# Scale and product of a last normalisation moved into PSUM, pieces divided anew between four engines

## The chip, the cores and the metric

The program runs on the eight cores of one Trainium2 chip. Each core has five engines with queues of their own: PE (TensorE, matrix multiplication), DVE (VectorE), ACT (ScalarE), POOL (GpSimd) and SP, which here only issues DMAs. SBUF is the working memory with 128 partitions, PSUM the small memory into which PE writes; here it is used as two halves of four banks with 512 fp32 columns each. All engines but SP read and write SBUF; PE, DVE and ACT work on PSUM. The metric is the device time of the slowest core in microseconds.

## The reference

For x of shape (32, 256, 56, 56), fp32:

```
y     = conv 3x3 of x, each channel by itself (padding 1)
y     = relu(batchnorm1(y))
q     = proj_w (64x256) y + proj_b            for every pixel
dist2 = |q - prototype_e|^2                   for 4 prototypes
w     = softmax_e(-|gamma| dist2)
mixed = sum_e w_e * (expert_w_e (256x256) y)
out   = relu(batchnorm2(mixed) + x)
```

Both batch normalisations take mean and variance over all images and pixels of the batch, so `out` can be begun only when `mixed` is there for every pixel. The second one is, for every channel, `mixed * scale + shift`.

## The kernel before

**Stages.** Every core computes the convolution for all channels and stores it in device memory, then goes over all 784 tiles of 128 pixels again and computes the mixture for its own 32 of the 256 output channels. The mixture (128 partitions x 784 tiles x 32 channels, fp32) stays in SBUF (`mixed`, or `mixture` by tiles). The tiles are worked off in 99 units (`UNITS`, mostly of eight tiles). SP loads the convolution of unit u+3 when PE is done with unit u, and lays other transfers between these loads. Then DVE finishes the statistics, and L715 to L730 make scale and shift of the second normalisation (`aff2`, two rows of 32 values, the same on all partitions).

**Last stage.** The mixture is cut into 16 pieces of 49 tiles, 1568 columns each. A piece is finished in one of two ways.

- The ten pieces of `OTHER_PIECES`: DVE multiplies the piece by the scale in place (L799), POOL adds the shift to the piece of x in place (L552), DVE adds the two (L824), ACT takes the relu in place (L625).
- The six pieces of `PE_PIECES`: DVE multiplies by the scale (L799), PE adds up the scaled piece, the piece of x and the shift in PSUM, as products with an identity matrix (L501, L502) and with ones (L504, the shift in three bf16 terms); ACT takes the relu from PSUM to SBUF in two instructions, one bank (L631) and three banks (L632). The pieces alternate between the halves of PSUM.

SP stores the pieces in order 0 to 15 (L402). The three bf16 terms of the shift are made by DVE in L808 to L814, behind the first two products.

**Order.** Every engine works through its queue in program order; waits on semaphores hold up whatever is queued behind. DVE's order of products is written out in `SCALE_ORDER`: the products run ahead of the sums. POOL begins its additions when the shift is there.

**Places for x.** There are 14 places for pieces of x. Five in `resid` are loaded during the mixture stage (`OWN_AT`: behind the loads after units 40, 48, 56, 64 and 72), four in `ring` when the last unit is done, five at the end of `arena` when the statistics are done (`aggregated`). Pieces 14 and 15 use the places of 0 and 1 again, and are loaded behind the stores of pieces 0 and 1.

Of the kernel before, what the change touches and what calls it, by code (L numbers as in the profile page):

```python
# [26 lines left out]
ALU = mybir.AluOpType  # L27
ACT = mybir.ActivationFunctionType
# [6 lines left out]
OWN = COUT // CORES  # L35
P = 128
# [75 lines left out]
FLUSHES = 16  # L112
# [32 lines left out]
def build(nc, x, x_last_row, x_last_col, taps, term_masks, taps_place, bn1s, bn1b, proj, projT, projb, protoT, gamma,  # L145
# [8 lines left out]
    with ctx:  # L154
# [3 lines left out]
        def sem(name):  # L158
            return ctx.enter_context(nc.semaphore(name))
# [129 lines left out]
        x_res_in = [sem(f"x_own_loaded{i}") for i in range(X_PLACES)]  # L289
        shifted, scaled, summed, out_ready = sem("x_shifted"), sem("mixture_scaled"), sem("summed"), sem("out_ready")  # L290
        ident_cleared, ident_ready, pe_summed, shift_ready = sem("identity_cleared"), sem("identity_ready"), sem("summed_by_pe"), sem("shift_terms_ready")
# [35 lines left out]
        def _(sp):  # L327
# [72 lines left out]
            for i in range(PIECES):  # L400
                sp.wait_ge(out_ready, i + 1)
# [7 lines left out]
        def _(pe):  # L409
# [81 lines left out]
            for k, i in enumerate(PE_PIECES):  # L491
                pe.wait_ge(x_res_in[i % X_PLACES], 16 * (i // X_PLACES + 1))
                pe.wait_ge(scaled, SCALE_ORDER.index(i) + 1)
                pe.wait_ge(shift_ready, 1)
                if k >= 2:
                    pe.wait_ge(out_ready, PE_PIECES[k - 2] + 1)
                first = 0
                for bank, n in enumerate(BANK_TILES):
                    there = psum[k % 2][:, bank * BANK:bank * BANK + n * OWN]
                    at = i * PIECE_TILES + first  # L500
                    nc.tensor.matmul(there, ident[:, :], mixed[:, at * OWN:(at + n) * OWN], start=True, stop=False)  # L501
                    nc.tensor.matmul(there, ident[:, :], x_res(i)[:, first:first + n].rearrange("p t o -> p (t o)"),  # L502
                                     start=False, stop=False)
# [3 lines left out]
                done.then_inc(pe_summed, 1)  # L507

        @block.gpsimd
        def _(pool):  # L510
# [37 lines left out]
            pool.wait_ge(norm_ready, 2)  # L548
            for i in OTHER_PIECES:
                pool.wait_ge(x_res_in[i % X_PLACES], 16 * (i // X_PLACES + 1))  # L550
                own = x_res(i)
                nc.gpsimd.tensor_tensor(own, own, aff2[:, 1, :].unsqueeze(1).broadcast_to([P, PIECE_TILES, OWN]),  # L552
                                        ALU.add).then_inc(shifted, 1)

        @block.scalar
        def _(act):
# [63 lines left out]

            for i in range(PIECES):
                if i not in PE_PIECES:
                    act.wait_ge(summed, OTHER_PIECES.index(i) + 1)
                    piece = mixed[:, i * PIECE:(i + 1) * PIECE]
                    nc.scalar.activation(piece, piece, ACT.Relu).then_inc(out_ready, 1)  # L625
                    continue
                k = PE_PIECES.index(i)
                act.wait_ge(pe_summed, k + 1)
                split = i * PIECE + BANK_TILES[0] * OWN
                rest = BANK_TILES[1] * OWN  # L630
                nc.scalar.activation(mixed[:, i * PIECE:split], psum[k % 2][:, 0:BANK_TILES[0] * OWN], ACT.Relu)  # L631
                nc.scalar.activation(mixed[:, split:(i + 1) * PIECE].rearrange("p (j q) -> p j q", q=rest),  # L632
                                     psum[k % 2][:, BANK:].rearrange("p (j q) -> p j q", q=BANK)[:, :, 0:rest],
                                     ACT.Relu).then_inc(out_ready, 1)

        @block.vector
        def _(dve):
# [157 lines left out]


            def scale(i):
                piece = mixture[:, i * PIECE_TILES:(i + 1) * PIECE_TILES, :]
                nc.vector.tensor_tensor(piece, piece, aff2[:, 0, :].unsqueeze(1).broadcast_to([P, PIECE_TILES, OWN]),  # L799
                                        ALU.mult).then_inc(scaled, 1)  # L800

            dve.wait_ge(norm_ready, 2)
            to_scale = list(SCALE_ORDER)
            scale(to_scale.pop(0))
            scale(to_scale.pop(0))

# [9 lines left out]
            for k, i in enumerate(OTHER_PIECES):  # L816

                ahead = OTHER_PIECES[min(k + 1, len(OTHER_PIECES) - 1)]
                while ahead in to_scale:
                    scale(to_scale.pop(0))  # L820
                dve.wait_ge(scaled, SCALE_ORDER.index(i) + 1)
                dve.wait_ge(shifted, k + 1)
                piece = mixture[:, i * PIECE_TILES:(i + 1) * PIECE_TILES, :]
                nc.vector.tensor_tensor(piece, piece, x_res(i), ALU.add).then_inc(summed, 1)  # L824

# [79 lines left out]
```

## Time and profile before

| what | us |
|---|---|
| three runs: median (lowest to highest) | 1326.24 (1323.84 to 1327.62) |
| the profiled execution: time | 1324.84 |
| its span on the slowest core, core 4 | 1323.0 |
| spans of the eight cores | 1304.8 to 1323.0 |
| DVE busy in the span | 1032.9 |
| PE busy in the span | 1019.7 |
| ACT busy in the span | 715.9 |
| POOL busy in the span | 585.4 |

All views are of core 4. Its times count from its first instruction. The busy shares are means over stages with different limits: POOL is idle through the whole mixture stage and works again in the last stage only, so what matters here is read from the timeline after 1239 us. An instruction that waits for access to its operands counts as busy in these views: its row only gets longer.

### The profile page before, as it was taken

How to read it: one execution, taken by the hardware profiler on the slowest of the kernel's cores; microseconds unless marked ns; L12 is line 12 of the kernel's file. 1: busy time of each engine (PE TensorE's matmuls, PEld its weight loads, DVE VectorE, ACT ScalarE, POOL GpSimd, SP SyncE). 2: the span in 40 equal slices, each digit the busy share in tenths (PEclk: the TensorE clock that was granted, in tenths of full speed). 3: DMA queues.
4: the chain of work that ended last, by engine and by line, in shares of the span. 5: the costliest groups of instructions: out<-in, count | busy, mean ns of one | idle time of the engine just before them, and what ended most of it. 6: DMA issues, size and time to landing. Idle time of an engine off the chain costs nothing.

```text
span 1323.0 us, 18136 instructions; the slowest of 8 cores (1304.8 to 1323.0 us)
## 1 busy us (share of the span) xinstructions
PE 1019.7 (77%) x6344; PEld 743.5 (56%) x6344; DVE 1032.9 (78%) x2060; ACT 715.9 (54%) x744; POOL 585.4 (44%) x532
## 2 busy tenths in 40 slices
PE   3677767666676766666669999989999999989065
PEld 1223323222333322332259999979999889989033
DVE  7777777677777777777848888898888888788997
ACT  3456555555655555655545665545665455655024
POOL 7778877778888777887800000000000000000567
PEclk9888888888988898998879999999999999999578
DMA  6999999999999999999868888856666655554538
GB/s 170 327 304 309 322 310 303 289 304 313 320 319 318 305 317 313 316 328 304 315 209 264 267 271 272 270 171 209 230 207 212 216 184 195 197 181 128 219 103 334
DMA packets 110361, 345.44 MB, mean 261 GB/s; under 512 B 35712, under 2 KB 55360, under 8 KB 102080
## 3 DMA queue, kind: packets, MB, share of 16 engines
q1 hardware_dynamic: 97616, 338.66, 77.7%
q0 software_dynamic: 8192, 4.81, 1.8%
q10 hardware_dynamic: 4464, 0.83, 0.3%
q8 instruction: 51, 0.84, 0.3%
q14 instruction: 38, 0.31, 0.1%
HBM read 228.56 MB, written 115.61 MB: 260 GB/s over the span
## 4 chain that ended last, share of the span: by engine, by line
PE 42%; DMA 32%; DVE 9%; POOL 8%; issue 3%; ACT 2%; POOLq 2%; SPq 2%; ACTq 0%; DVEq 0%
PE psum L479 32%; DMA taps_x_kept_then_mixture<-in_x 31%; PE psum L447 9%; POOL taps_x_kept_then_mixture L527 5%; DVE stats L753 2%; POOLq L154 2%; DVE taps_x_kept_then_mixture L776 1%; POOL taps_x_kept_then_mixture L552 1%; POOL ept_and_stats_then_x_own L552 1%; DVE q_norm L767 1%; POOL n_conv_then_y_then_x_own L552 1%; DVE taps_x_kept_then_mixture L782 1%; ACT n_conv_then_y_then_x_own L600 1%; DMA n_conv_then_y_then_x_own<-conv_scratch 1%; ACT n_conv_then_y_then_x_own L581 1%
## 5 line engine op out<-in xcount | busy, mean ns | idle before, releaser
L447 PE MATMUL psum<-taps_x_kept_then_mixture 128*64 128x392 f32 x2048 | 435.0, 575 | 206.3 <-POOL taps_x_kept_then_mixture L527 124.5
L479 PE MATMUL psum<-xperts_projection_linear,n_conv_then_y_then_x_own 128*128 128x196 f32 x3136 | 527.3, 331 | 23.4 <-ACT n_conv_then_y_then_x_own L600 23.4
L479 PEld LDWEIGHTS psum<-xperts_projection_linear,n_conv_then_y_then_x_own 128*128 128x128 f32 x3136 | 522.5, 191 | 27.9 <-ACT n_conv_then_y_then_x_own L600 23.4
L447 PEld LDWEIGHTS psum<-taps_x_kept_then_mixture 128*64 128x64 f32 x2048 | 185.2, 155 | 415.2 <-issue 331.4
L527 POOL COPY taps_x_kept_then_mixture<-taps_x_kept_then_mixture 16x1344 f32<-16x1344 f32 x128 | 323.8, 2529 | 123.2 <-DMA taps_x_kept_then_mixture<-in_x 122.3
L667 DVE COPY taps_x_kept_then_mixture<-taps_x_kept_then_mixture 32x2688 f32<-32x2688 f32 x128 | 202.8, 1585 | 150.2 <-DMA taps_x_kept_then_mixture<-in_x 149.9
L552 POOL TENSOR_TENSOR ept_and_stats_then_x_own<-ept_and_stats_then_x_own,affine 128x1568 f32<-128x1568 f32 x4 | 38.2, 9575 | 584.9 <-DVE affine L730 572.2
L561 ACT ACTIVATE taps_x_kept_then_mixture<-taps_x_kept_then_mixture 16x1344 f32<-16x1344 f32 x128 | 169.1, 1321 | 200.6 <-DMA taps_x_kept_then_mixture<-in_x 200.5
L705 DVE BATCH_NORM_STATS2 ept_and_stats_then_x_own<-n_conv_then_y_then_x_own 128x6 f32<-128x392 f32 x512 | 252.4, 556 | 10.3 <-ACT n_conv_then_y_then_x_own L581 6.3
L600 ACT ACTIVATE n_conv_then_y_then_x_own<-n_conv_then_y_then_x_own,affine 128x1024 f32<-128x1024 f32 (+1 forms) x198 | 231.9, 1218 | 6.5 <-DMA n_conv_then_y_then_x_own<-conv_scratch 6.5
L581 ACT ACTIVATE n_conv_then_y_then_x_own<-psum 128x1568 f32<-128x1568 f32 x128 | 188.8, 1475 | 54.2 <-PE psum L447 45.9
L308 POOL DMA_DIRECT2D taps_x_kept_then_mixture<-in_x x256 | 152.2, 599 | 3.4 <-issue 3.4
L614 ACT ACTIVATE exps<-distance_beyond_nearest,gamma_signs 128x32 f32<-128x32 f32 (+1 forms) x99 | 31.8, 321 | 184.7 <-DVE distance_beyond_nearest L771 184.7
L776 DVE TENSOR_TENSOR taps_x_kept_then_mixture<-psum,gates 128x1024 f32<-128x1024 f32 (+1 forms) x99 | 120.2, 1214 | 3.4
L611 ACT ACTIVATE taps_x_kept_then_mixture<-psum 128x512 f32<-128x512 f32 (+1 forms) x99 | 58.4, 590 | 49.1 <-PE psum L479 49.1
L782 DVE TENSOR_TENSOR taps_x_kept_then_mixture<-taps_x_kept_then_mixture 128x512 f32<-128x512 f32 (+1 forms) x99 | 67.7, 684 | 2.9
L767 DVE TENSOR_REDUCE q_norm<-taps_x_kept_then_mixture 128x8 f32<-128x512 f32 (+1 forms) x99 | 66.3, 670 | 0.0
L765 DVE TENSOR_TENSOR distances<-psum,constant_of_distance 128x32 f32<-128x32 f32 (+1 forms) x99 | 18.9, 191 | 42.3 <-ACT taps_x_kept_then_mixture L611 41.7
L773 DVE TENSOR_REDUCE exp_total<-exps 128x8 f32<-128x32 f32 (+1 forms) x99 | 18.4, 186 | 38.7 <-ACT exps L614 38.7
L501 PE MATMUL psum<-taps_x_kept_then_mixture,identity 128*128 128x384 f32 (+1 forms) x48 | 22.8, 559 | 31.6 <-DVE shift_in_terms L814 24.5
L625 ACT ACTIVATE taps_x_kept_then_mixture<-taps_x_kept_then_mixture 128x1568 f32<-128x1568 f32 x10 | 15.1, 1511 | 58.0 <-DVE taps_x_kept_then_mixture L824 58.0
L783 DVE TENSOR_TENSOR taps_x_kept_then_mixture<-taps_x_kept_then_mixture 128x256 f32<-128x256 f32 (+1 forms) x99 | 41.8, 422 | 3.4
(109 smaller groups left out, 460.6 us busy)
## 6 DMA issues: line engine op xcount, KB each, us to landing
taps_x_kept_then_mixture<-in_x SPq DMA_DIRECT2D x128, 784.0 KB, 13.6
conv_scratch<-n_conv_then_y_then_x_own SPq DMA_DIRECT2D x128, 688.0 KB, 13.5
n_conv_then_y_then_x_own<-conv_scratch SPq DMA_DIRECT2D x85, 1024.0 KB, 6.3
out<-taps_x_kept_then_mixture SPq DMA_DIRECT2D x16, 784.0 KB, 5.0
n_conv_then_y_then_x_own<-conv_of_last_columns SPq DMA_DIRECT2D x12, 1024.0 KB, 5.4
conv_of_last_columns<-taps_x_kept_then_mixture SPq DMA_DIRECT2D x11, 768.0 KB, 8.8
ept_and_stats_then_x_own<-in_x_own SPq DMA_DIRECT2D x7, 784.0 KB, 6.7
taps_x_kept_then_mixture<-in_x POOLq DMA_DIRECT2D x256, 18.0 KB, 6.6
```

The source lines that it names most:

```text
L308: queue.dma_start(x_rows[CORNER_AT:QUAD:CORNER_STEP, s, h * GRID:(h + 1) * GRID - 1, 0:GRID_ROW - N], x[p, CORNER_FROM:len(TOP), h].rearra ...
L447: done = nc.tensor.matmul(psum[p % 2][h * POS:(h + 1) * POS, j * BANK:j * BANK + SUB], taps_at[:, block % 2, 2 * (p % BLOCK_PAIRS) + h, :] ...
L479: done = nc.tensor.matmul(unit_psum(u)[:, t, 0:COLUMNS], y[:, u % CV_SLOTS, g, t * P:(t + 1) * P], weights[:, g, :], start=g == 0, stop=g ...
L527: nc.gpsimd.tensor_copy(x_ring[BELOW_AT:BELOW_AT + len(TOP), p % X_SLOTS, 1, 0:DOWN], x_ring[BASE_AT:BASE_AT + len(TOP), p % X_SLOTS, 1, G ...
L561: nc.scalar.activation(x_ring[BELOW_AT:BELOW_AT + len(TOP), p % X_SLOTS, 0, 0:DOWN], x_ring[BASE_AT:BASE_AT + len(TOP), p % X_SLOTS, 0, GR ...
L581: nc.scalar.activation(stage[:, p % STAGE_SLOTS].rearrange("p (j q) -> p j q", q=SUB), psum[p % 2][:, :].rearrange("p (j q) -> p j q", q=B ...
L600: nc.scalar.activation(here, here, ACT.Relu, bias=aff1[:, 1, g:g + 1], scale=aff1[:, 0, g:g + 1]).then_inc(y_ready, 1)
L667: nc.vector.tensor_copy(x_rows[BESIDE_AT:P, s, :, 0:GRID_ROW - N], x_rows[BASE_AT:BASE_AT + QUAD, s, :, N:]).then_inc(beside_copied, 1)
L705: done = nc.vector.bn_stats(st1[:, p % STAGE_SLOTS, 6 * j:6 * (j + 1)], stage[:, p % STAGE_SLOTS, j * SUB:(j + 1) * SUB])
L767: nc.vector.tensor_reduce(out=q_norm[:, 0:n], in_=squares[:, 0:n], axis=AX.X, op=ALU.add).then_inc(summed_q, 1)
L776: nc.vector.tensor_tensor(prod[:, 0:n], here[:, :, 0:EXPERT_COLS].rearrange("p t (e o) -> p t e o", e=E), gates[:, 0:n].unsqueeze(3).broad ...
L782: step(nc.vector.tensor_tensor(prod[:, 0:n, 0:E // 2], prod[:, 0:n, 0:E // 2], prod[:, 0:n, E // 2:], ALU.add))
```

## The change

The division is now nine pieces by DVE, POOL and ACT, and seven by PE: 1, 3, 5, 7, 9, 11 and 14. The scale is copied into the last 32 columns of PSUM's second half (`scale_again`), and DVE's products read it there. For the nine pieces the product is no longer written in place but into the same half of PSUM (`scaled_piece`), and the sum reads it from there, with x from SBUF; the next product waits for the sum. The products of the PE pieces still go to SBUF; DVE makes five of them and POOL two (pieces 11 and 14), between its additions. All PE pieces use PSUM's first half; PE and ACT hand it over in two parts of two banks. ACT and SP follow `OUT_ORDER`, and the semaphores of the two kinds of pieces are separate. Ten pieces of x instead of five are loaded during the mixture stage, behind units 36, 42, ..., 90, and the four in `ring` after the last unit; nothing waits for the statistics any more.

```
-OWN_AT = [2 * FLUSHES + 8 * (i + 1) for i in range(R_SLOTS)]
+EARLY = R_SLOTS + LATE_SLOTS
+OWN_AT = [2 * FLUSHES + 6 * i + 4 for i in range(EARLY)]
-PE_PIECES = (2, 4, 6, 9, 11, 14)
+PE_PIECES = [1, 3, 5, 7, 9, 11, 14]
+POOL_SCALES = PE_PIECES[5:]
-SCALE_ORDER = [0, 2, 1, 4, 3, 6, 5, 9, 7, 8, 11, 10, 14, 12, 13, 15]
+OUT_ORDER = [0, 1, 2, 3, 4, 5, 6, 7, 8, 10, 9, 12, 11, 13, 14, 15]
...
+        scaled_piece = psum[1][:, 0:PIECE].rearrange("p (t o) -> p t o", o=OWN)
+        scale_again = psum[1][:, 4 * BANK - OWN:]
...
             sp.wait_ge(unit_done, UNITS)
-            for i in range(R_SLOTS, R_SLOTS + RING_SLOTS):
+            for i in range(EARLY, X_PLACES):
                 load_own(i)
-            sp.wait_ge(aggregated, PAIRS + 1)
-            for i in range(R_SLOTS + RING_SLOTS, X_PLACES):
-                load_own(i)
...
             for k, i in enumerate(PE_PIECES):
                 pe.wait_ge(x_res_in[i % X_PLACES], 16 * (i // X_PLACES + 1))
-                pe.wait_ge(scaled, SCALE_ORDER.index(i) + 1)
+                if i in POOL_SCALES:
+                    pe.wait_ge(scaled_pool, POOL_SCALES.index(i) + 1)
+                else:
+                    pe.wait_ge(scaled, k + 1)
                 pe.wait_ge(shift_ready, 1)
-                if k >= 2:
-                    pe.wait_ge(out_ready, PE_PIECES[k - 2] + 1)
                 first = 0
                 for bank, n in enumerate(BANK_TILES):
-                    there = psum[k % 2][:, bank * BANK:bank * BANK + n * OWN]
+                    if k >= 1 and bank == 0:
+                        pe.wait_ge(evacuated_half, k)
+                    if k >= 1 and bank == 2:
+                        pe.wait_ge(out_ready_pe, k)
+                    there = psum[0][:, bank * BANK:bank * BANK + n * OWN]
...
+            for k, i in enumerate(OTHER_PIECES):
+                shift(i)
+                if k in (5, 7):
+                    piece = mixture[:, POOL_SCALES[(k - 5) // 2] * PIECE_TILES:(POOL_SCALES[(k - 5) // 2] + 1) * PIECE_TILES, :]
+                    nc.gpsimd.tensor_tensor(piece, piece, aff2[:, 0, :].unsqueeze(1).broadcast_to([P, PIECE_TILES, OWN]),
+                                            ALU.mult).then_inc(scaled_pool, 1)
...
+                act.wait_ge(pe_summed, 2 * k + 1)
+                nc.scalar.activation(mixed[:, i * PIECE:split], psum[0][:, 0:BANK_TILES[0] * OWN], ACT.Relu)
+                nc.scalar.activation(mixed[:, split:split + rest], psum[0][:, BANK:BANK + rest], ACT.Relu).then_inc(evacuated_half, 1)
+                act.wait_ge(pe_summed, 2 * k + 2)
+                nc.scalar.activation(mixed[:, split + rest:(i + 1) * PIECE].rearrange("p (j q) -> p j q", q=rest),
+                                     psum[0][:, 2 * BANK:].rearrange("p (j q) -> p j q", q=BANK)[:, :, 0:rest],
+                                     ACT.Relu).then_inc(out_ready_pe, 1)
...
+            step(nc.vector.tensor_copy(scale_again, aff2[:, 0, :]))
+            every_tile = scale_again.unsqueeze(1).broadcast_to([P, PIECE_TILES, OWN])
...
-            scale(to_scale.pop(0))
-            scale(to_scale.pop(0))
...
-                ahead = OTHER_PIECES[min(k + 1, len(OTHER_PIECES) - 1)]
-                while ahead in to_scale:
-                    scale(to_scale.pop(0))
-                dve.wait_ge(scaled, SCALE_ORDER.index(i) + 1)
+                if k < len(PE_PIECES) - len(POOL_SCALES):
+                    scale(PE_PIECES[k])
+                step(nc.vector.tensor_tensor(scaled_piece, tiles_of(i), every_tile, ALU.mult))
                 dve.wait_ge(shifted, k + 1)
-                piece = mixture[:, i * PIECE_TILES:(i + 1) * PIECE_TILES, :]
-                nc.vector.tensor_tensor(piece, piece, x_res(i), ALU.add).then_inc(summed, 1)
+                nc.vector.tensor_tensor(tiles_of(i), scaled_piece, x_res(i), ALU.add).then_inc(summed, 1)
+                dve.wait_ge(summed, k + 1)
```

DVE's queue from the end of the normalisation, before. The row names the line, the operation, output and inputs by their names, and the output's shape; `taps_x_kept_then_mixture` is the arena that holds the mixture.

```order
L799 TENSOR_TENSOR taps_x_kept_then_mixture<-taps_x_kept_then_mixture,affine 128x1568 [waits norm_ready]
L799 TENSOR_TENSOR taps_x_kept_then_mixture<-taps_x_kept_then_mixture,affine 128x1568
L808 CAST shift_high<-affine 96x32
...
L814 CAST shift_in_terms<-shift_rest 32x416
L799 TENSOR_TENSOR taps_x_kept_then_mixture<-taps_x_kept_then_mixture,affine 128x1568
L824 TENSOR_TENSOR taps_x_kept_then_mixture<-taps_x_kept_then_mixture,kept_and_stats_then_x_own 128x1568 [waits x_shifted,mixture_scaled]
L799 TENSOR_TENSOR taps_x_kept_then_mixture<-taps_x_kept_then_mixture,affine 128x1568 x2
```

The same place in the changed kernel, where `kept_and_stats_then_x_own` is still a place of x:

```order
L827 COPY psum<-affine 128x32 [waits norm_ready]
L837 CAST shift_high<-affine 96x32 [waits vector_step_done]
...
L843 CAST shift_in_terms<-shift_rest 32x416
L834 TENSOR_TENSOR taps_x_kept_then_mixture<-taps_x_kept_then_mixture,psum 128x1568
L849 TENSOR_TENSOR psum<-taps_x_kept_then_mixture,psum 128x1568
L851 TENSOR_TENSOR taps_x_kept_then_mixture<-psum,kept_and_stats_then_x_own 128x1568 [waits x_shifted,vector_step_done]
L834 TENSOR_TENSOR taps_x_kept_then_mixture<-taps_x_kept_then_mixture,psum 128x1568 [waits summed]
```

The terms of the shift come first now, and the group of a PE product, a product into PSUM and a sum follows five times; four pairs without a PE product end the queue.

## Rows read from the trace of the kernel before

**Rows 1.** The head of the page.
```profile
span 1323.0 us, 18136 instructions; the slowest of 8 cores (1304.8 to 1323.0 us)
```
**Rows 2.** Timeline, DVE and POOL: start us, us, engine line op out<-in xcount.
```profile
1239.43 0.19 DVE L730 TENSOR_TENSOR affine<-bn_params,newton 128x32 f32<-128x32 f32 x1
1239.71 5.08 POOL L552 TENSOR_TENSOR ept_and_stats_then_x_own<-ept_and_stats_then_x_own,affine 128x1568 f32<-128x1568 f32 x1 [572.23 <-DVE affine L730]
1241.37 5.07 DVE L799 TENSOR_TENSOR taps_x_kept_then_mixture<-taps_x_kept_then_mixture,affine 128x1568 f32<-128x1568 f32 x1
1246.36 3.46 DVE L808 CAST shift_high<-affine 96x32 bf16<-96x32 f32 x1
...
1253.18 10.36 POOL L552 TENSOR_TENSOR n_conv_then_y_then_x_own<-n_conv_then_y_then_x_own,affine 128x1568 f32<-128x1568 f32 x3
1256.73 3.42 DVE L811 TENSOR_TENSOR shift_rest<-shift_rest,shift_high 96x32 f32<-96x32 f32 x1
1260.18 0.73 DVE L814 COPY shift_in_terms<-shift_high 32x416 bf16<-32x416 bf16 x2
1260.93 0.58 DVE L814 CAST shift_in_terms<-shift_rest 32x416 bf16<-32x416 f32 x1
```
**Rows 3.** Timeline of the end: POOL, DVE and ACT.
```profile
1291.18 24.72 POOL L552 TENSOR_TENSOR ept_and_stats_then_x_own<-ept_and_stats_then_x_own,affine 128x1568 f32<-128x1568 f32 x1 [12.63 <-DMA ept_and_stats_then_x_own<-in_x_own]
...
1310.76 1.78 DVE L824 TENSOR_TENSOR taps_x_kept_then_mixture<-taps_x_kept_then_mixture 128x1568 f32<-128x1568 f32 x1
...
1316.00 1.79 DVE L824 TENSOR_TENSOR taps_x_kept_then_mixture<-taps_x_kept_then_mixture,ept_and_stats_then_x_own 128x1568 f32<-128x1568 f32 x1 [3.47 <-POOL ept_and_stats_then_x_own L552]
1317.83 1.51 ACT L625 ACTIVATE taps_x_kept_then_mixture<-taps_x_kept_then_mixture 128x1568 f32<-128x1568 f32 x1 [2.32 <-DVE taps_x_kept_then_mixture L824]
```
**Rows 4.** DVE's products, L799: duration ns min/median/max, first and last start.
```profile
L799 DVE TENSOR_TENSOR taps_x_kept_then_mixture<-taps_x_kept_then_mixture,affine x16: 1776/1778/5079, 1239.7 to 1309.1; 128x1568 f32<-128x1568 f32 x16
```
**Rows 5.** DVE by shape, mixture stage: xcount | busy us, mean ns | idle before.
```profile
L776 DVE TENSOR_TENSOR taps_x_kept_then_mixture<-psum,gates 128x1024 f32<-128x1024 f32 x97 | 118.8, 1224 | 3.3
L782 DVE TENSOR_TENSOR taps_x_kept_then_mixture<-taps_x_kept_then_mixture 128x512 f32<-128x512 f32 x97 | 66.8, 689 | 2.8
```
**Rows 6.** First stage: DVE's statistics (min/median/max ns); busy time by engine.
```profile
L705 DVE BATCH_NORM_STATS2 ept_and_stats_then_x_own<-n_conv_then_y_then_x_own x512: 549/552/571, 26.2 to 668.5; 128x6 f32<-128x392 f32 x171
...
0.00:560.00 560.00, 374.64 (x2610) 164.14 (x2612) 415.75 (x661) 313.94 (x269) 437.98 (x439) 0.89 0.95 303
```
**Rows 7.** Timeline of PE: where the pieces 2, 6, 9 and 14 begin.
```profile
1261.65 1.73 PE L501 MATMUL psum<-taps_x_kept_then_mixture,identity 128*128 128x416 f32 x2 [24.48 <-DVE shift_in_terms L814]
...
1285.01 0.94 PE L501 MATMUL psum<-taps_x_kept_then_mixture,identity 128*128 128x416 f32 x2 [1.38 <-ACT taps_x_kept_then_mixture L632]
...
1291.04 0.86 PE L501 MATMUL psum<-taps_x_kept_then_mixture,identity 128*128 128x416 f32 x2
...
1303.73 0.94 PE L501 MATMUL psum<-taps_x_kept_then_mixture,identity 128*128 128x416 f32 x2 [0.23 <-ACT taps_x_kept_then_mixture L632]
```
**Rows 8.** Windows: us, PE PEld DVE ACT POOL busy (x), PEclk, DMA, GB/s.
```profile
1261.60:1270.00 8.40, 8.34 (x20) 4.29 (x20) 8.40 (x2) 0.00 (x0) 8.40 (x3) 0.74 0.00 0
1285.00:1310.00 25.00, 24.50 (x80) 13.15 (x80) 25.00 (x16) 14.09 (x14) 18.82 (x1) 1.00 0.92 341
```
**Rows 9.** ACT's two instructions for a PE piece: xcount | busy us, mean ns.
```profile
L632 ACT ACTIVATE taps_x_kept_then_mixture<-psum 128x1152 f32<-128x1152 f32 x6 | 6.7, 1122 | 0.0
L631 ACT ACTIVATE taps_x_kept_then_mixture<-psum 128x416 f32<-128x416 f32 x6 | 3.0, 498 | 0.0
```
**Rows 10.** Timeline of SP's issues: loads of units (L371), of x (L376).
```profile
709.32 5.83 SPq L371 DMA_DIRECT2D n_conv_then_y_then_x_own<-conv_scratch  x2
...
719.94 5.82 SPq L371 DMA_DIRECT2D n_conv_then_y_then_x_own<-conv_scratch  x2
...
903.17 0.60 SPq L376 DMA_DIRECT2D ept_and_stats_then_x_own<-in_x_own  x1
907.92 37.66 SPq L371 DMA_DIRECT2D n_conv_then_y_then_x_own<-conv_scratch  x8
```

More of the change, by code:

```diff
@@ L289, in build @@
         x_res_in = [sem(f"x_own_loaded{i}") for i in range(X_PLACES)]
-        shifted, scaled, summed, out_ready = sem("x_shifted"), sem("mixture_scaled"), sem("summed"), sem("out_ready")
+        shifted, scaled, scaled_pool, summed = sem("x_shifted"), sem("mixture_scaled"), sem("mixture_scaled_by_pool"), sem("summed")
+        out_ready, out_ready_pe = sem("out_ready"), sem("out_ready_of_pe_pieces")
+        evacuated_half = sem("first_half_of_pe_piece_evacuated")
         ident_cleared, ident_ready, pe_summed, shift_ready = sem("identity_cleared"), sem("identity_ready"), sem("summed_by_pe"), sem("shift_terms_ready")
@@ L394, in _ @@
             sp.wait_ge(unit_done, UNITS)
-            for i in range(R_SLOTS, R_SLOTS + RING_SLOTS):
+            for i in range(EARLY, X_PLACES):
                 load_own(i)
-            sp.wait_ge(aggregated, PAIRS + 1)
-            for i in range(R_SLOTS + RING_SLOTS, X_PLACES):
-                load_own(i)
-            for i in range(PIECES):
-                sp.wait_ge(out_ready, i + 1)
+            for i in OUT_ORDER:
+                if i in PE_PIECES:
+                    sp.wait_ge(out_ready_pe, PE_PIECES.index(i) + 1)
+                else:
+                    sp.wait_ge(out_ready, OTHER_PIECES.index(i) + 1)
                 sp.dma_start(out[:, i * PIECE:(i + 1) * PIECE], mixed[:, i * PIECE:(i + 1) * PIECE]
@@ L506, in _ @@
                     first += n
-                done.then_inc(pe_summed, 1)
+                    if bank % 2:
+                        done.then_inc(pe_summed, 1)
         @block.gpsimd
@@ L548, in _, with shift @@
             pool.wait_ge(norm_ready, 2)
-            for i in OTHER_PIECES:
+            def shift(i):
                 pool.wait_ge(x_res_in[i % X_PLACES], 16 * (i // X_PLACES + 1))
@@ L618, in _, with relu, relu_of_pe @@
             nc.scalar.activation(root2[:, :], var2[:, :], ACT.Sqrt).then_inc(root_ready, 1)
[L621 to L626, printed above, removed]
-                k = PE_PIECES.index(i)
[L628 to L634, printed above, removed]
+            def relu(i):
+                act.wait_ge(summed, OTHER_PIECES.index(i) + 1)
+                piece = mixed[:, i * PIECE:(i + 1) * PIECE]
+                nc.scalar.activation(piece, piece, ACT.Relu).then_inc(out_ready, 1)
+            def relu_of_pe(i):
+                k = PE_PIECES.index(i)
+                split, rest = i * PIECE + BANK_TILES[0] * OWN, BANK_TILES[1] * OWN
+                act.wait_ge(pe_summed, 2 * k + 1)
[5 more added lines that the diff above has]
+                                     ACT.Relu).then_inc(out_ready_pe, 1)
+            for i in OUT_ORDER:
+                if i in PE_PIECES:
+                    relu_of_pe(i)
+                else:
+                    relu(i)
         @block.vector
@@ L794, in _, with tiles_of @@
             normalise(2, psum[1][:, 0:OWN], mean2[:, :], var2[:, :], root2[:, :], inv2[:, :], tmp2[:, :], aff2, bn2)
-            def scale(i):
-                piece = mixture[:, i * PIECE_TILES:(i + 1) * PIECE_TILES, :]
[L799 to L803, printed above, removed]
-            scale(to_scale.pop(0))
-            scale(to_scale.pop(0))
+            dve.wait_ge(norm_ready, 2)
+            step(nc.vector.tensor_copy(scale_again, aff2[:, 0, :]))
+            every_tile = scale_again.unsqueeze(1).broadcast_to([P, PIECE_TILES, OWN])
+            def tiles_of(i):
+                return mixture[:, i * PIECE_TILES:(i + 1) * PIECE_TILES, :]
+            def scale(i):
+                nc.vector.tensor_tensor(tiles_of(i), tiles_of(i), every_tile, ALU.mult).then_inc(scaled, 1)
             rows = slice(0, TERMS * TERM_AT)
```

8 lines of the change are left out of this document (4 added, 4 removed).

## The prediction

> **What bounds the kernel now.** I read the cores first: the page's head gives a profile of the slowest core, 1323.0 us of span in a run of 1324.84 [rows 1]. Then I read the timeline of that core from the end of the normalisation, since the change touches only what follows it, apart from loads. I call the end of L730, at 1239.43 + 0.19 = 1239.62, zero [rows 2]; from there the kernel needs 1323.0 − 1239.62 = 83.4 us.
>
> Those 83.4 us are a quarrel between VectorE and GpSimd. The four instructions L808 to L811 handle 96x32 elements, about the size of L730, which takes 0.19 us, yet each lasts about 3.4 [rows 2]. That is the length of one GpSimd addition: three of these with small VectorE work between them take 10.36, or 3.45 each. When a 1568-column product of VectorE stands against a GpSimd addition, each shows 5.07 or 5.08, which is 3.4 + 1.7: they run in turn, not together [rows 2]. A product alone lasts 1.78 and the worst of the sixteen 5.08 [rows 4]. The turn-taking is not fair either. The last addition shows 24.72 us, from 1291.18 to 1315.90; VectorE's stream of two-input instructions ran until 1310.76 + 1.78 = 1312.54, and 3.4 us after that GpSimd was done [rows 3]. VectorE's last sum, ScalarE's last relu (end 1319.34) and the last store (to 1323.0, so 3.66) follow one after the other. The bound is thus the exchange between the two engines and not the work of any one.
>
> **What goes on undisturbed.** VectorE does not always wait. The three copies L814 (0.73 for two, 0.58 for one) ran from 1260.18 to 1261.5, in the middle of the GpSimd additions that reach from 1253.18 to 1263.54 [rows 2]. In the first stage GpSimd was busy for 438 of 560 us, and the 512 statistics instructions, each with one input from SBUF, all lasted between 549 and 571 ns [rows 6]. What collided above either had two SBUF inputs or was a cast of fp32 to bf16 in an even shape. The new products and sums have one input in SBUF and one in PSUM, and so belong by their inputs with the undisturbed ones.
>
> The Trainium skill ("SBUF — State Buffer", Who interferes with whom) says that a VectorE instruction with at most one SBUF input, outside the two-port modes, does not contend with GpSimd, whereas two SBUF inputs or a two-port cast do. The trace agrees for 512 statistics instructions and shows nothing for a product into PSUM. By that rule the sum below stands, and without it the second rival would.
>
> **The change, step by step** (times from zero). *Opening of VectorE.* The two products ahead of L808 go; a 128x32 copy into PSUM, some 0.2 like L730, comes. The four small instructions still have two SBUF inputs or are casts and still wait for GpSimd, which starts its first addition at 0.09. The first is done at about 3.4 + 0.1 = 3.5, the other three at 13.9 (from L808's end, 1249.82, to L811's, 1260.15, it was 10.3), the copies at 15.3 (before: 21.9). PE can't start earlier than the end of the product of piece 1, at 15.3 + 1.8 = 17.1 (before: 22.0).
>
> *Stream of VectorE.* 14 products and 9 sums. What an instruction with PSUM costs: the reading L776, 1024 elements, shows 1224 ns; between 689 ns for 512 elements (L782) and 1778 for 1568 (L799), both from SBUF alone, one would expect 1217 [rows 4, 5]. Reading PSUM is thus free. No row shows VectorE writing to PSUM. From below it costs nothing or gains nothing that counts, as reading; from above I set a halved rate, 3.56 per product. I take 1.78, the nearest row, and 1.8 with the wait for its own forerunner. Five pairs with a PE piece cost 5 × 3 × 1.8 = 27.0, four without 4 × 2 × 1.8 = 14.4: the last sum is at 15.3 + 41.4 = 56.7. The single buffer in PSUM and the new wait on `summed` cost no more than that, since the waiting instruction's forerunner is on the same engine.
>
> *GpSimd.* 9 additions and 2 products, 11 × 3.45 = 38. The scale of piece 11 is its seventh, done at 24, that of piece 14 its tenth, at 34.5; PE wants them at 50 and 57. The x of piece 15 is loaded again after the store of piece 1 at about 27 and VectorE wants it shifted at 53. All of this lies beside VectorE and costs nothing. If the cover went, each GpSimd instruction would cost VectorE up to 3.4.
>
> *PE.* Seven pieces instead of six. The first of before began cold: 8.34 of PE in a window with granted clock 0.74, starting with 1.73 for two 416-column multiplications, against 0.86 later at a clock of 1.00 [rows 7, 8]. These are the 1.2 and the 2.4 GHz levels. Three pieces at the full level took from 1285.01 to 1303.73, 6.24 each, gaps included [rows 7]. PE starts at 17.2, is through piece 1 at 25.5 and through the seventh at 25.5 + 6 × 6.24 = 62.9. VectorE hands it a product every 5.4, so PE is not starved. It now owns one half of PSUM and waits for ScalarE's evacuation of each half piece. ScalarE needs 0.50 + 0.47 for the first two banks and 0.80 for the others (the slope between 498 ns at 416 and 1122 at 1152 columns [rows 9]); the first half is ready 3 us before the second, so the bank is empty by the time PE returns. Behind a late evacuation all further multiplications would queue; I see none.
>
> *End.* PE is what is late next. ScalarE empties the last half by 62.9 + 0.1 + 0.8 = 63.8. Piece 15, summed at 56.7, has waited behind it and is done at 65.3; its store needs the 3.66 of before and perhaps 0.2 for the store just ahead. The stage ends at 69.2.
>
> *Loads.* Ten pieces of x instead of five come during the mixture stage, issued by SP at 0.60 each behind a load that it issues anyway. Without x, two units took 719.94 − 709.32 = 10.62, 5.31 each; after an x load, eight loads of units span 37.66, which is seven times 5.31 and the last one's issue [rows 10]. I put them at nothing. From above, a load that held its unit back for its whole issue would cost 0.60, and five more of them 3.0. That SP need no longer wait for the statistics gains nothing in my sum.
>
> **Sum.** 83.4 − 69.2 = 14.2 us off the profiled run, 1324.84 − 14.2 = 1310.6. The median of the runs shown, 1326.24, lies 1.4 higher: 1312.0.
>
> **The rivals.**
> 1. *VectorE's writes to PSUM are slow.* Each product costs up to 1.78 more; nine of them put the last sum at 72.7 and the end at 72.7 + 1.5 + 3.7 = 77.9, a gain of 5.5: 1320.7. It begins to count when a product into PSUM exceeds 1.78 + (63.8 − 56.7) / 9 = 2.6. Against it: reading is free. For it: no row.
> 2. *The change does not do what it says*: VectorE and GpSimd still take turns. After the opening GpSimd has seven instructions left, each with one of VectorE's, 7 × 5.07 = 35.5; the other sixteen need 16 × 1.8 = 28.8. The last sum is at 79.6, the end at 84.8, 1.4 more than now: 1327.6, no change. Against it stand rows 6.
> 3. *PE stays at the low level*, the slower case. A piece there costs twice 6.2, 12.4; seven from 17.2 end at 104.0, and the stage at 110.3: 1353. It eats the gain from 14.2 / 6.2, some 2.3 pieces beyond the first. For it: before, idle PE began twice at the low level. Against it: after that PE ran 25 us at 1.00 with gaps of a fifth of a microsecond [rows 7, 8], and my PE has no larger ones.
> The Trainium skill ("TensorE: Matmul & The Clock Gate", A second HAM failure mode: psum-queue depth-cycling) tells of a kernel whose PE paused so often between groups over PSUM that its clock kept falling and rising; one PSUM half with two hand-overs per piece invites that. By that rule this third rival's time would come; the trace, with a hand-over per piece, does not show it.
> 4. *PE is quicker.* At the high level at once and without gaps, a piece at 5.9, it is done at 58.6, and the kernel at 1307.7; no further down than VectorE's 56.7, which gives 56.7 + 1.5 + 3.7 = 61.9 and 1304.7.
>
> **How the numbers follow.** Forecast 0.62, 1308 to 1316. Rival 1 with any slow loads 0.15 (of which 0.02 would be no change), rival 2 0.07, rival 3 0.07 (0.05 slower, the rest in between), rival 4 0.09. From 1306 to 1320.5 I count 0.62 + 0.12 + 0.06 = 0.80. Within 0.3%, about 4 us, a measurement of this kernel can't tell a difference. Faster by more: 0.62 + 0.13 + 0.09 + 0.01 = 0.85; same 0.10; slower 0.05.
>
> **What would show it.** Right: the small instructions after the normalisation still 3.4 us; products and sums of 1568 columns at 1.8 beside GpSimd at 3.4 to 3.5 with no 5 and no 24; PE from 17 to 63 without gaps, clock 1.00 after the first piece; ScalarE's last relu waiting for PE. Wrong: products into PSUM over 2.6, VectorE at 5 while GpSimd runs, a granted clock near 0.5 past the first piece, units in the mixture stage longer than 5.31 after loads of x.

## The result and the profile after

| | before | after |
|---|---|---|
| median of the runs (three before, four after) | 1326.24 us | 1307.59 us |
| profiled execution: time | 1324.84 | 1311.51 |
| its span on the slowest core | 1323.0 | 1309.7 |
| last stage on that core (end of normalisation to end of span) | 83.4 | 67.3 |
| last stage, lowest and highest of the eight cores | 83.4 to 83.6 | 67.3 to 68.9 |

The kernel became 1.3% faster: the ratio of the times is 0.9871, 95% interval 0.9832 to 0.9910. The prediction was 1312.0 us in a range from 1306 to 1320.5. Medians, here and below, are over fast runs: a fourth run of before, 1406.30, and seven runs of the experiments, at 1376.19 or more, were in a slower state and are left out.

The last stage is the cleanest measure here. It is the span minus the end of the line that makes the shift, read on each core. In these two runs it differs by 1.6 us at most between the cores, while the time ahead of it lies anywhere between 1221 and 1242 us on the cores of before and after. The stage lost 83.4 − 67.3 = 16.1 us (15.3 between the medians of the eight cores, 83.5 and 68.2). The medians of the times lie 18.7 apart and the ratio's interval, times 1326, stands for 12 to 22; what the medians show beyond 16 is within the scatter of the time ahead of the stage, and I give it no cause.

In the timeline of after (core 6) the normalisation ends at 1242.36, which I call zero again. Columns are start, duration, engine, line, operation, output<-inputs, shapes, and in brackets the idle time before and what ended it:

```profile
1242.17 0.19 DVE L759 TENSOR_TENSOR affine<-bn_params,newton 128x32 f32<-128x32 f32 x1
1242.45 10.37 POOL L565 TENSOR_TENSOR ept_and_stats_then_x_own<-ept_and_stats_then_x_own,affine 128x1568 f32<-128x1568 f32 x3 [572.94 <-DVE affine L759]
1242.63 3.34 DVE L837 CAST shift_high<-affine 96x32 bf16<-96x32 f32 x1
...
1252.89 3.42 DVE L840 TENSOR_TENSOR shift_rest<-shift_rest,shift_high 96x32 f32<-96x32 f32 x1
...
1257.69 1.79 DVE L834 TENSOR_TENSOR taps_x_kept_then_mixture<-taps_x_kept_then_mixture,psum 128x1568 f32<-128x1568 f32 x1
1259.40 1.79 DVE L849 TENSOR_TENSOR psum<-taps_x_kept_then_mixture,psum 128x1568 f32<-128x1568 f32 x1
1259.74 1.72 PE L512 MATMUL psum<-taps_x_kept_then_mixture,identity 128*128 128x416 f32 x2 [19.82 <-DVE taps_x_kept_then_mixture L834]
1261.22 1.79 DVE L851 TENSOR_TENSOR taps_x_kept_then_mixture<-psum,ept_and_stats_then_x_own 128x1568 f32<-128x1568 f32 x1
...
1267.38 0.86 PE L512 MATMUL psum<-taps_x_kept_then_mixture,identity 128*128 128x416 f32 x2
...
1277.05 3.55 POOL L565 TENSOR_TENSOR ept_and_stats_then_x_own<-ept_and_stats_then_x_own,affine 128x1568 f32<-128x1568 f32 x1
...
1297.12 0.86 PE L512 MATMUL psum<-taps_x_kept_then_mixture,identity 128*128 128x416 f32 x2
1297.26 1.79 DVE L851 TENSOR_TENSOR taps_x_kept_then_mixture<-psum,ept_and_stats_then_x_own 128x1568 f32<-128x1568 f32 x1
...
1303.26 0.81 ACT L655 ACTIVATE taps_x_kept_then_mixture<-psum 128x768 f32<-128x768 f32 x1 [2.02 <-PE psum L515]
1303.97 1.50 ACT L645 ACTIVATE taps_x_kept_then_mixture<-taps_x_kept_then_mixture 128x1568 f32<-128x1568 f32 x1
```

Read it against [rows 2, 3]. The opening is as slow as before: L837 to L840, 96x32 elements each, still last as long as a GpSimd addition. From L834 on the quarrel is over. The long instructions of VectorE take 1.79 while GpSimd takes 3.5 beside them, and the 24.72 of the last addition has become 3.55. PE runs from 1259.74 without a hole and is what ends late; ScalarE's last half piece, the relu of piece 15 and the store follow.

The products into PSUM and GpSimd's additions, by line (duration in ns: least, median, most):

```profile
L849 DVE TENSOR_TENSOR psum<-taps_x_kept_then_mixture,psum x9: 1790/1790/1796, 1259.4 to 1295.4; 128x1568 f32<-128x1568 f32 x9
L851 DVE TENSOR_TENSOR taps_x_kept_then_mixture<-psum,ept_and_stats_then_x_own x4: 1791/1791/1791, 1261.2 to 1297.3; 128x1568 f32<-128x1568 f32 x4
L565 POOL TENSOR_TENSOR n_conv_then_y_then_x_own<-n_conv_then_y_then_x_own,affine x3: 3511/3538/3543, 1259.7 to 1270.1; 128x1568 f32<-128x1568 f32 x3
```

The most is as low as the median; before, it was 5079 against 1778 [rows 4].

### The profile page after: what moved, and what is told of

It reads as the page before. It is cut to its first block, busy times and chain, and to the rows that moved or that the text cites. A ratio compares the mean times of both kernels' runs of the same rounds, so it can differ in the third digit from the quotient of the medians.

```text
span 1309.7 us, 18186 instructions; the slowest of 8 cores (1289.7 to 1309.7 us)
## 1 busy us (share of the span) xinstructions
PE 1023.1 (78%) x6364; PEld 744.7 (57%) x6364; DVE 1014.6 (77%) x2058; ACT 717.8 (55%) x752; POOL 561.6 (43%) x533
## 4 chain that ended last, share of the span: by engine, by line
PE 44%; DMA 35%; DVE 10%; POOL 6%; ACT 2%; issue 2%; SPq 1%; ACTq 0%; POOLq 0%; DVEq 0%
DMA taps_x_kept_then_mixture<-in_x 32%; PE psum L485 31%; PE psum L453 9%; POOL taps_x_kept_then_mixture L539 6%; DVE stats L782 2%; DMA n_conv_then_y_then_x_own<-conv_scratch 2%; DVE taps_x_kept_then_mixture L805 1%; PE psum L512 1%; PE psum L513 1%; DMA taps_x_kept_then_mixture<-in_x_last_col 1%; ACT n_conv_then_y_then_x_own L620 1%; DVE q_norm L796 1%; DVE taps_x_kept_then_mixture L811 1%; DVE taps_x_kept_then_mixture L812 1%; ACT exps L634 0%
## 5 line engine op out<-in xcount | busy, mean ns | idle before, releaser
L565 POOL TENSOR_TENSOR ept_and_stats_then_x_own<-ept_and_stats_then_x_own,affine 128x1568 f32<-128x1568 f32 x4 | 13.9, 3499 | 572.9 <-DVE affine L759 572.9
L601 ACT ACTIVATE n_conv_then_y_then_x_own<-psum 128x1568 f32<-128x1568 f32 x128 | 188.7, 1474 | 47.3 <-PE psum L453 38.2
L425 PEld LDWEIGHTS psum<-tap_terms,taps_x_kept_then_mixture 27*128 27x128 bf16 x1024 | 10.9, 93 | 52.6 <-issue 52.6
```

The source lines that it names most:

```text
L601: nc.scalar.activation(stage[:, p % STAGE_SLOTS].rearrange("p (j q) -> p j q", q=SUB), psum[p % 2][:, :].rearrange("p (j q) -> p j q", q=B ...
```

## The experiments

**Two theories.** Theory 1: a VectorE instruction with both inputs in SBUF (or a cast like that of 96x32; the cast of 32x416 in L843 was not held up, and no run tests what sets the two apart) and a GpSimd instruction exclude each other, and a PSUM input in place of one of the two ends that; this is where the gain comes from. Theory 2: the gain comes from the new division of the pieces, the new order and the early loads. The first four runs undo or do one part each. The stage of every run was measured as above and is that of its slowest core; the eight cores lie up to 2.0 us apart in the first six runs and up to 3.3 in the last three.

**Both operands back in SBUF, all else as changed.**

```
-            every_tile = scale_again.unsqueeze(1).broadcast_to([P, PIECE_TILES, OWN])
+            every_tile = aff2[:, 0, :].unsqueeze(1).broadcast_to([P, PIECE_TILES, OWN])
...
-                step(nc.vector.tensor_tensor(scaled_piece, tiles_of(i), every_tile, ALU.mult))
+                step(nc.vector.tensor_tensor(tiles_of(i), tiles_of(i), every_tile, ALU.mult))
-                nc.vector.tensor_tensor(tiles_of(i), scaled_piece, x_res(i), ALU.add).then_inc(summed, 1)
+                nc.vector.tensor_tensor(tiles_of(i), tiles_of(i), x_res(i), ALU.add).then_inc(summed, 1)
```

> The changed kernel with nothing in PSUM for VectorE's 1568-column work: products read the scale from SBUF and write in place, sums read two SBUF operands. Division nine/seven, orders, early loads and GpSimd's two products stay. Stage means from the end of the normalisation to the end of the span: 83.4 us before, 67.3 changed. Theory 1 (two SBUF inputs and a GpSimd instruction exclude each other, and taking them apart is the gain): the 5 us rows come back, GpSimd's seven instructions after the opening each cost VectorE one turn of 5.07, stage 80 to 90, estimate 84.8; time 1320 to 1331. Theory 2 (the new division, order and early loads are the gain): stage 67 to 70, time as the changed kernel, 1308 to 1311.

Measured: 1329.44 us, ratio 1.0037 (0.9992 to 1.0082); stage 88.0. The timeline of its VectorE and GpSimd, and under it what PE waited for in the stage (total us, times, longest):

```profile
1253.09 5.07 DVE L849 TENSOR_TENSOR taps_x_kept_then_mixture<-taps_x_kept_then_mixture,affine 128x1568 f32<-128x1568 f32 x1
1258.20 4.97 DVE L851 TENSOR_TENSOR taps_x_kept_then_mixture<-taps_x_kept_then_mixture,ept_and_stats_then_x_own 128x1568 f32<-128x1568 f32 x1
...
1276.49 5.04 POOL L565 TENSOR_TENSOR ept_and_stats_then_x_own<-ept_and_stats_then_x_own,affine 128x1568 f32<-128x1568 f32 x1
...
1283.11 1.78 DVE L849 TENSOR_TENSOR taps_x_kept_then_mixture<-taps_x_kept_then_mixture,affine 128x1568 f32<-128x1568 f32 x1
...
1315.71 0.81 ACT L655 ACTIVATE taps_x_kept_then_mixture<-psum 128x768 f32<-128x768 f32 x1 [2.01 <-PE psum L515]
```

```profile
PE psum L512 <- DVE taps_x_kept_then_mixture L834: 34.3, 3, 21.7
```

While GpSimd has work, both engines need 5 us per instruction; once its last addition is through (1276.49 + 5.04), VectorE falls back to 1.78 with the same operands. The stage was 3.2 longer than theory 1's estimate, and within its range. The VectorE term was right: the last sum ended 77.8 after the normalisation, where the estimate, that of rival 2, has 79.6. What I had left out is PE: its products from VectorE came every 15 us until GpSimd was done, so PE's last pieces were late and ScalarE's last half began at 1315.71, 3.7 after the last sum (1312.03). Theory 2 falls: with the division, the order and the early loads, but without PSUM, the stage is 4.6 us *longer* than before. No run keeps the old division and moves only VectorE's operands (PE uses both halves of PSUM there), so what the division is worth beside PSUM stays open.

**Only the scale back in SBUF** (the first two lines of that diff). The products have two SBUF inputs, the sums one.

> The changed kernel, only the 14 products of VectorE read the scale from SBUF again (two SBUF inputs); they still write where they did, the nine sums still read PSUM and SBUF. Theory 1: products at up to 5 us while GpSimd runs, sums at 1.8 throughout; seven turns of 5.07 and 13 instructions of 1.8 after the opening put the last sum near 74 and the stage at about 79 (75 to 82), 1319 to 1324. Theory 2: stage 67 to 70.

Measured: 1321.14 us, ratio 0.9978 (0.9941 to 1.0016); stage 84.4, which is 2.4 above theory 1's range (75 to 82) and far from theory 2's 67 to 70. One product, GpSimd's instruction beside it, and the sum after it:

```profile
1253.58 5.08 DVE L849 TENSOR_TENSOR psum<-taps_x_kept_then_mixture,affine 128x1568 f32<-128x1568 f32 x1
1256.96 5.06 POOL L572 TENSOR_TENSOR taps_x_kept_then_mixture<-taps_x_kept_then_mixture,affine 128x1568 f32<-128x1568 f32 x1
1258.70 1.79 DVE L851 TENSOR_TENSOR taps_x_kept_then_mixture<-psum,ept_and_stats_then_x_own 128x1568 f32<-128x1568 f32 x1
```

The product stands still, the sum does not: it lasts 1.79 in the midst of GpSimd's 5.06. So it is the inputs that count, by instruction, and a write to PSUM alone frees nothing. The last sum ended 72.6 after the normalisation, where theory 1 had it near 74. The miss is again PE: it was short of products for 29.3 us in all, and the stage ended 11.8 after the last sum instead of 5.

**Only the product back in SBUF** (the last four lines of the diff). The products read the scale from PSUM and write in place; the sums have two SBUF inputs.

> The changed kernel, only the nine sums of VectorE read two SBUF operands again (the product is written in place in SBUF); all products read the scale from PSUM. Theory 1: products at 1.8 throughout, sums at up to 5 while GpSimd runs; a group of product, product and sum takes 8.6 instead of 5.4 as long as GpSimd has work, PE gets its pieces later, stage about 73 (70 to 76), 1311 to 1317. Theory 2: stage 67 to 70.

Measured: 1316.16 us, ratio 0.9930 (0.9893 to 0.9967); stage 74.9. Products and sums by line:

```profile
L849 DVE TENSOR_TENSOR taps_x_kept_then_mixture<-taps_x_kept_then_mixture,psum x9: 1780/1780/1789, 1256.4 to 1300.5; 128x1568 f32<-128x1568 f32 x9
L851 DVE TENSOR_TENSOR taps_x_kept_then_mixture<-taps_x_kept_then_mixture,ept_and_stats_then_x_own x4: 1791/4273/4955, 1258.2 to 1302.3; 128x1568 f32<-128x1568 f32 x4
```

Here the sums collide and the products do not. The scale in PSUM is worth 84.4 − 67.3 = 17.1, the product in PSUM 74.9 − 67.3 = 7.6, both together 88.0 − 67.3 = 20.7. The two don't add up; I take it that whatever waits gives the others room, which no run tests.

**Only the early loads.** The kernel before, with ten loads of x during the mixture stage.

```
-OWN_AT = [2 * FLUSHES + 8 * (i + 1) for i in range(R_SLOTS)]
+EARLY = R_SLOTS + LATE_SLOTS
+OWN_AT = [2 * FLUSHES + 6 * i + 4 for i in range(EARLY)]
...
-            for i in range(R_SLOTS, R_SLOTS + RING_SLOTS):
-                load_own(i)
-            sp.wait_ge(aggregated, PAIRS + 1)
-            for i in range(R_SLOTS + RING_SLOTS, X_PLACES):
+            for i in range(EARLY, X_PLACES):
                 load_own(i)
```

> The kernel before with the ten early loads of x alone (places of x as in the changed kernel, no wait for the statistics), everything else as before. Theory 1: no row of the last stage waited for the late loads, and units took 5.31 us with or without a load, so stage 83 to 84 and time within 0.3% of 1326. Theory 2: a part of the 16 us gain, at least 3.

Measured: 1322.13 us, ratio 0.9985 (0.9957 to 1.0014); stage 83.4. No gain and no price that can be measured.

**GpSimd waits until the shift terms are done.** In the changed kernel the opening is the last place where both engines still collide: 13.6 us for four tiny instructions.

```
-            pool.wait_ge(norm_ready, 2)
+            pool.wait_ge(shift_ready, 1)
```

> The changed kernel, in which GpSimd begins its first addition when the terms of the shift are there and not when the shift is there. Theory 1: the four small VectorE instructions wait for nobody and take 0.2 each instead of 3.4, PE starts at 4.6 us after the normalisation instead of 17.4, GpSimd's 38 us lie beside VectorE's stream as before; stage 67.3 - 12.8 = 54.5 (53.5 to 56.5), time about 1295. A rival (theory 3: the stores of the output, 784 KB each, bind once the rest is quick): the stage does not go below 60. Theory 2 says nothing on it: no change, 67.

Measured: 1295.67 us, ratio 0.9796 (0.9721 to 0.9870); stage 55.1, that is 12.2 less than in the changed kernel (13.0 between the medians of the eight cores). The opening on VectorE, GpSimd and PE (the normalisation ends at 1231.41):

```profile
1231.68 0.18 DVE L837 CAST shift_high<-affine 96x32 bf16<-96x32 f32 x1
...
1233.96 10.46 POOL L565 TENSOR_TENSOR ept_and_stats_then_x_own<-ept_and_stats_then_x_own,affine 128x1568 f32<-128x1568 f32 x3 [573.33 <-DVE shift_in_terms L843]
...
1235.94 1.73 PE L512 MATMUL psum<-taps_x_kept_then_mixture,identity 128*128 128x416 f32 x2 [6.98 <-DVE taps_x_kept_then_mixture L834]
```

The cast needs 0.18 instead of 3.34. GpSimd starts 2.6 after the normalisation, and PE 4.5 after it instead of 17.4. Theory 3, by which the stores would have kept the stage at 60 or more, falls with the 55.1.

**The same wait in the kernel before.**

```
-            pool.wait_ge(norm_ready, 2)
+            pool.wait_ge(shift_ready, 1)
             for i in OTHER_PIECES:
```

> The kernel before, with GpSimd's additions waiting for the three shift terms instead of for the shift alone. Theory 1 (VectorE's two-SBUF instructions and GpSimd's instructions exclude each other, whatever the order): the four small instructions fall to 0.2 us each, but the ten additions of GpSimd (34) and the 26 long instructions of VectorE (44) must still be served one after the other, 78 and the end of about 5: the last stage stays at 82 to 86 us against 83.4, the median within 0.3% of before. The rival (the opening is a loss by itself, as in the run of the changed kernel with the same edit, where the stage fell by 12.2): the stage is 71 to 74 and the median 1311 to 1315.

Measured: 1322.96 us, ratio 1.0019 (0.9981 to 1.0057); stage 87.1, 1.1 above theory 1's bracket and far from the rival's 71 to 74. The small instructions did fall; VectorE's L808 and its last sum, and GpSimd's additions by line:

```profile
1239.72 0.17 DVE L808 CAST shift_high<-affine 96x32 bf16<-96x32 f32 x1
...
1314.23 1.78 DVE L824 TENSOR_TENSOR taps_x_kept_then_mixture<-taps_x_kept_then_mixture,ept_and_stats_then_x_own 128x1568 f32<-128x1568 f32 x1
```

```profile
L552 POOL TENSOR_TENSOR n_conv_then_y_then_x_own<-n_conv_then_y_then_x_own,affine x3: 5042/5042/5043, 1255.5 to 1265.5; 128x1568 f32<-128x1568 f32 x3
L552 POOL TENSOR_TENSOR taps_x_kept_then_mixture<-taps_x_kept_then_mixture,affine x3: 5039/5041/5045, 1270.5 to 1280.5; 128x1568 f32<-128x1568 f32 x3
```

This run says most about the kernel before. Neither the slow opening nor the 24.72 of the last addition [rows 3] was what it lost time on: both are gone here, since GpSimd now gets a steady turn in every 5.04, and the stage is no shorter. As long as both engines' work excludes the other's, ten additions of 3.4 and 26 instructions of 1.7 must be served one by one, 34 + 44 = 78, whoever waits where. The last sum ended 79.7 after the normalisation (1314.23 + 1.78 − 1236.27), and 78.2 in before (1316.00 + 1.79 − 1239.62 [rows 2, 3]). The run with both operands in SBUF fits the same count: eleven instructions of 3.4 and 23 of 1.7 make 76.5, and its last sum ended at 77.8. The 3.7 by which the stage is longer are 1.6 at the last sum, 1.1 of the last relu behind an evacuation on ScalarE, and 1.1 at the store, each rounded.

**Ten pieces on VectorE's side, six on PE.** Since PE ended 4 us behind VectorE, one piece is moved.

```
-PE_PIECES = [1, 3, 5, 7, 9, 11, 14]
-POOL_SCALES = PE_PIECES[5:]
+PE_PIECES = [1, 3, 5, 7, 9, 12]
+POOL_SCALES = PE_PIECES[4:]
```

(`OUT_ORDER` becomes 0 to 6, 8, 7, 10, 9, 11, 13, 12, 14, 15.)

> The changed kernel with ten pieces for VectorE and six for PE (1, 3, 5, 7, 9, 12), as many as before, GpSimd scaling 9 and 12, the order of relus and stores fitted to it. The step under test is that PE's seven pieces set the end: then PE ends at 54.8 after the normalisation, VectorE's last sum at 58.7 sets the end and the stage is 63.8 (63 to 65), time 1303 to 1305. If the nine/seven division is what gains (theory 2), it is slower than the changed kernel: stage above 69.

Measured: 1309.07 us, ratio 0.9898 (0.9834 to 0.9963); stage 64.6. PE's last piece begins at 1289.34 and VectorE's last sum at 1295.99, so now VectorE ends the stage:

```profile
1289.34 0.86 PE L512 MATMUL psum<-taps_x_kept_then_mixture,identity 128*128 128x416 f32 x2
...
1295.99 1.79 DVE L851 TENSOR_TENSOR taps_x_kept_then_mixture<-psum,ept_and_stats_then_x_own 128x1568 f32<-128x1568 f32 x1
```

The stage is 2.7 shorter than that of the changed kernel; the time can't tell the two apart.

**Both edits together.**

> Both edits: GpSimd waits for the shift terms, and ten pieces for VectorE, six for PE. If the two are independent: 63.8 - 12.7 = 51.1 (50 to 53.5), time about 1291. GpSimd's twelve instructions from 2.6 on end at 44, just when VectorE wants piece 15, so GpSimd may become the bound and add up to 2. Theory 3 (stores bind): not below 58.

Measured: 1290.80 us, ratio 0.9764 (0.9704 to 0.9824); stage 52.1. With one more piece GpSimd's twelve instructions end 44.3 after the normalisation, and VectorE, whose last sum ends at 46.4, waits for GpSimd, though only for half a microsecond:

```profile
1277.90 1.79 DVE L851 TENSOR_TENSOR taps_x_kept_then_mixture<-psum,ept_and_stats_then_x_own 128x1568 f32<-128x1568 f32 x1 [0.51 <-POOL ept_and_stats_then_x_own L565]
```

**Piece 15 ahead of piece 14.** The nine and seven pieces, with the wait in GpSimd, and

```
-OUT_ORDER = [0, 1, 2, 3, 4, 5, 6, 7, 8, 10, 9, 12, 11, 13, 14, 15]
+OUT_ORDER = [0, 1, 2, 3, 4, 5, 6, 7, 8, 10, 9, 12, 11, 13, 15, 14]
```

> The changed kernel with GpSimd waiting for the shift terms and ScalarE's and SP's order ending in 15, 14 instead of 14, 15. If the end is PE's last piece, then ScalarE's evacuation and then the relu of piece 15, as the trace of the run without this order shows (stage 55.1), the relu of 15 (1.5) now lies beside PE's last piece: the last stage ends 1.3 to 1.6 earlier, 53.5 to 53.8. The rival (the last store's transfer sets the end, since two stores of 0.8 MB now come closer together or the evacuation's two halves are just as late): 54.8 to 55.3. The median moves by less than can be measured; the stage decides.

Measured: 1290.56 us, ratio 0.9765 (0.9691 to 0.9839); stage 53.1 on the slowest core. The median over the cores is 53.6, and 55.2 without the order: 1.6 less, about the length of the relu (1.5) that now lies beside PE's last piece. ScalarE's last instructions:

```profile
1269.75 2.90 ACT L645 ACTIVATE taps_x_kept_then_mixture<-taps_x_kept_then_mixture 128x1568 f32<-128x1568 f32 x2
...
1274.99 0.81 ACT L655 ACTIVATE taps_x_kept_then_mixture<-psum 128x768 f32<-128x768 f32 x1 [1.55 <-PE psum L515]
```

This kernel and the one before it have the shortest stages, 53.1 and 52.1 (52.8 to 54.1 and 52.0 to 55.3 over the cores), and beat the changed kernel's 67.3 by 14 to 15 us; which of the two is faster neither the stages nor the times tell.

## Why the prediction was right, and where it was off

| step (us; times from zero) | predicted | measured |
|---|---|---|
| opening of VectorE done, from zero | 15.3 | 15.3 |
| long VectorE instruction with PSUM | 1.78 | 1.79 |
| last sum done | 56.7 | 56.7 |
| GpSimd, eleven instructions | 38 | 38.2 |
| PE starts | 17.2 | 17.4 |
| PE's first piece | 8.34 | 7.64 |
| each of the six others | 6.24 | 5.95, the last 6.11 |
| PE done | 62.9 | 60.9 |
| last relu done | 65.3 | 63.1 |
| from there to the end of the span | 3.9 | 4.2 |
| stage | 69.2 | 67.3 |

*The quarrel and its end.* Right, in the way stated: the first three runs undo it by halves, and each time the long ones among the 1568-column instructions are exactly those with two SBUF inputs. The unknown cost, VectorE writing to PSUM, was taken from the row of reading [rows 5] and came out at 1.79; rival 1 is out. Rival 2 is out by the same rows. The Trainium skill ("SBUF — State Buffer", Who interferes with whom) puts the line just there, between one SBUF input and two. In the prediction the trace had nothing for a product into PSUM; now 1790 ns beside GpSimd's 3.5 us agrees with it.

*The mis-sized term: PE's pace.* I took 6.24 per piece from three pieces of before with their gaps [rows 7]. The gaps were those of the old arrangement, not PE's own. The starts in before are 1285.01, 1291.04, 1297.32 and 1303.73: 6.03 without a gap, 6.28 and 6.41 with one. In the timeline of before, VectorE, PE and ScalarE:

```profile
1295.44 3.48 DVE L799 TENSOR_TENSOR taps_x_kept_then_mixture<-taps_x_kept_then_mixture,affine 128x1568 f32<-128x1568 f32 x2
...
1297.32 0.94 PE L501 MATMUL psum<-taps_x_kept_then_mixture,identity 128*128 128x416 f32 x2 [0.17 <-issue]
...
1300.65 1.51 ACT L625 ACTIVATE taps_x_kept_then_mixture<-taps_x_kept_then_mixture 128x1568 f32<-128x1568 f32 x1 [3.59 <-DVE taps_x_kept_then_mixture L824]
...
1302.47 1.12 ACT L632 ACTIVATE taps_x_kept_then_mixture<-psum 128x1152 f32<-128x1152 f32 x1
...
1303.73 0.94 PE L501 MATMUL psum<-taps_x_kept_then_mixture,identity 128*128 128x416 f32 x2 [0.23 <-ACT taps_x_kept_then_mixture L632]
```

The piece that PE had finished by 1297.3 stood in ScalarE's queue behind a relu that waited 3.59 for a sum of VectorE; its evacuation ended at 1302.47 + 1.12 = 1303.59, and only then could PE go on, at 1303.73. For the 0.17 at 1297.32 the trace names no releaser; it fits VectorE's product of piece 11, the first of the two that begin at 1295.44, which ended 1.78 later at 1297.22. In after no PE wait stands between pieces: they begin 5.95 apart, and the last one takes 6.11 to its end. That gives 5 × 0.29 + 0.13 = 1.6; with 0.7 on the first piece, minus 0.2 for the start, PE was done 2.1 earlier, which is the 1.9 in the stage and a little more, the store taking back 0.3. The median came out 4.4 below the forecast; 1.9 of that is the stage, and the rest I put down to the time ahead of it, which scatters by more; no run shows a cause for it. So rival 4 was half right: the pace was its 5.9, but not the start. The first piece ran cold as in before. The two windows show it (length, then busy time of PE, PEld, DVE, ACT and POOL with instructions, PE's granted clock, share and rate of the DMAs):

```profile
1257.50:1266.00 8.50, 6.26 (x16) 3.42 (x17) 8.40 (x6) 2.41 (x3) 8.50 (x3) 0.67 0.08 32
1266.00:1303.50 37.50, 37.23 (x126) 20.58 (x124) 32.54 (x19) 20.40 (x26) 14.60 (x5) 1.00 0.89 336
```

After the first piece the clock is 1.00, the 2.4 GHz level, to the end: rival 3 is out; two hand-overs per piece with no gap at them did not lower the clock. The rule of the Trainium skill that I had set beside it ("TensorE: Matmul & The Clock Gate", A second HAM failure mode: psum-queue depth-cycling) did not apply here.

*The loads.* Put at nothing; measured alone, nothing.

*What I did not see.* The prediction kept the slow opening as given and counted 15.3 for it. One line more, and it falls to under 3: the changed kernel left 12.2 us lying there, three quarters of what it gained.

## What to carry to other kernels

Where VectorE and GpSimd show rows whose length is the sum of both, count the work that excludes each other and add it up: that sum was the bound here, and moving a wait within it gained nothing, as the wait in the kernel before showed (83.4 to 87.1). Taking one SBUF input out of an instruction, by keeping a small operand or a short-lived product in PSUM, takes it out of that sum; once most is out, look for the small instructions left in it, for there the same wait was worth 12.2 us. And take a pace from pieces without gaps, then ask of each gap whether the change keeps its cause.

## What the runs showed of the hardware

- Writing to PSUM and reading a broadcast operand from it cost VectorE nothing that counts: 1790 ns with the scale read from PSUM and the product written there, 1780 to 1790 with the product written to SBUF, 1778 with everything in SBUF.
- The exclusion goes by the single instruction. In the run with only the scale in SBUF, products of 3.2 to 5.1 us and sums of 1.79 alternate beside the same GpSimd stream.
- An instruction of 0.18 us waits as long as a long one: beside GpSimd it lasts 3.34 to 3.42 us, a whole GpSimd addition, for 96x32 elements.
- Turns are not always taken. Before, one addition stood for 24.72 us beside VectorE's stream [rows 3], while in three of the runs above (both operands in SBUF, the scale in SBUF, the wait in the kernel before) both engines changed over every 5.04. On all eight cores of before, the long addition is the one that GpSimd begins after a pause of some 12 us for a load of x, while VectorE's instructions follow each other without a gap; ahead of the pause the two take turns there too. The run with only the early loads shows the same. What decides between the two was not tried.

```profile
1289.81 24.95 POOL L550 TENSOR_TENSOR ept_and_stats_then_x_own<-ept_and_stats_then_x_own,affine 128x1568 f32<-128x1568 f32 x1 [12.40 <-DMA ept_and_stats_then_x_own<-in_x_own]
```
